# A gated cross-attention and mixture-of-experts kernel: a two-step scale for z, nine early tiles, another order in the eighth batch, and a rearranged prologue

## The chip, the cores and the metric

The kernel runs on one core of a Trainium2 chip. The metric is the device time of one execution in microseconds (us), the median of the timed runs.

## The reference

x has 8 batches of 512 tokens with 256 features, ctx_768 8 batches of 512 context tokens with 192. Cut to what matters:

```python
x = x + tanh(g_xattn) * xattn(layernorm(x, eps=1e-5), ctx_768)   # 4 heads of 64
x = x + tanh(g_ffn)   * ffn(layernorm(x, eps=1e-5))

def xattn(q, kv):                       # softmax(q k^T / 8) v, per head
    qh, kh, vh = heads(q @ Wq.T), heads(kv @ Wk.T), heads(kv @ Wv.T)
    return merge(softmax(qh @ kh.T * 64**-0.5) @ vh) @ Wo.T + bo

def ffn(x):                             # 8 experts, the best 2 of each token
    logits = _ln(x, eps=1e-6) * scale + bias, then @ router_w.T + router_b
    topw, topi = top_k(softmax(logits), 2); topw /= topw.sum()
    expert e:  gelu((_ln(x, eps=1e-6) * ls[e] + lb[e]) @ w1[e].T + b1[e]) @ w2[e].T + b2[e]
    return sum over the two experts of topw * expert(x)
```

In the second half a token is normalised twice in a row: once with eps 1e-5, and the result once more with eps 1e-6. With variance v the two together are one scale, (v + 1e-5)^-0.5 times (v/(v + 1e-5) + 1e-6)^-0.5.

## The kernel before, in words

PE is TensorE, DVE VectorE, ACT ScalarE, POOL GpSimd; SP is the queue that issues most of the DMAs. Every float32 product is made of float16 halves: a "high" half (a float16 copy, mostly on ScalarE) and a "low" half (what is left, mostly on VectorE), and three matmuls high x high, high x low, low x high. Each engine's program is written out by hand, and semaphores tie them together; each engine does its instructions in order.

**Prologue** (to about 28 us). PE first does 110 matmuls on ones (L1155), then the steps of the list FIRST: k0, k1, xT0, xT1, q0, q1, v0, v1 (a step is a half of a projection or of a transposition; `side` emits it on PE, ACT and DVE). `split_projection` (L1362 and L1364, DVE) makes the halves of a weight: k, q, v, and o behind the gates, ahead of the first row maxima. SP's `place` (L557) copies k's and q's halves inside the on-chip memory into the layout of the scores: eight DMAs for k, four for q. The router's bias takes two fp32 products on PE (L1164), and then come the first two `scores`. `residual` (POOL, L690) adds tanh(g)*bo to x. x statistics are `x_stats` (DVE, L1335), the scale of x `scale_of_x` (POOL, L678 to L681).

**Batches 0 to 7.** A batch has 16 units, one for each (token tile of 128, head). In unit u, PE transposes the probabilities of u (`turn`, L1134), makes the scores of u+2, does a side step if one belongs to the unit, and weighs the values with unit u-1's probabilities (`weigh`). DVE makes the row maximum of u+2 (L1647) and the low half of the turned probabilities (L1512), ACT the exponential of u+1 (L904) and the high half (L922). Beside these lie, by hand-written tables (`UNIT_OF`, `AT`, `ROUTE`, `LAST_*`):
- for the next batch, k, q, v and xT (units 2 to 13): xT's low halves are POOL's `turned_low` (L736), and q0 on PE waits for xT1's;
- for the batch before, its output projection (units 1 to 3), the statistics of the result (`z_statistics`, units 3 and 4, L1347 and L1352), the scale (`scale_of_z`, POOL, L699 to L708), the normalising (`normalise_z`, ACT, units 7 and 8, L867), zT, the router's logits (unit 12), the routing (12 small DVE steps by `ROUTE`), and in unit 15 the prefix of the counts, which `places` ends with a cast of the slots to int32 (L1438);
- POOL scatters rows to the experts' regions in DRAM (L728, 8 indirect DMAs) two batches later, scales w1 by 64 (L717) and makes its low half (L712);
- w2's 16 pieces: ACT's `w2_high` (L897), DVE's `w2_low` (L1547). Pieces 0 and 1 are done in batch 0 in units 13 and 14 (`FIRST_W2`), the others in batch 7 (`LAST_W2_HIGH`, `LAST_W2_LOW`) and behind it. A piece is loaded by SP when its buffer is free. The weights of batches 0 to 6 occupy the memory that w2 takes over.

Batch 7 has no next batch; its values stay float32. In its unit 14 PE turns the rows of the first expert tile, after three of the four `normalise` (L1655, L1657), and behind unit 15 the rest of its own side steps are done between the first expert tiles (`finish`).

**Experts.** 36 tiles of 256 rows: each turns its rows (`rows_turn`, L1178), normalises by the expert's scale (DVE, L1672), makes halves (ACT L908, DVE L1681), the hidden layer (`hidden`, 48 matmuls of 256 columns), Gelu (ACT L980), halves of it (ACT L993 or DVE L1699, and DVE L1701), and the second product (`back`, 48 matmuls). `finish_rows` (L1708 to L1727) applies the gate and GpSimd adds the rows to DRAM (L798). The first EARLY_TILES = 7 tiles are full ones that need no row of the last batch; in the tiles of SCALAR_HIGH ACT makes the high half. The next 7 are mixed tiles, which need the pad rows (SP, L619, eight DMAs, behind `tables` 2) and all scattered rows; then 4 pairs of half tiles, then the 18 late full tiles. DVE works out which tile has which expert: `plan_mixed` before tile 4, `plan_halves` before tile 5, `plan_late` before tile 6, each with a `plan` of 11 linked small steps. When the pairs are done, the accumulated rows are copied to `out`, and later tiles add there.

## Time and profile before

| | us |
|---|---|
| timed runs | 764.75, 765.27, 769.51 |
| median | 765.27 |
| the profiled execution | 769.73 |
| its span, first to last instruction | 768.0 |
| PE / DVE / ACT / POOL busy | 711.1 / 595.5 / 448.3 / 369.6 |
| mean granted clock of TensorE | 0.974 of 2.4 GHz |

Times of the rows count from the start of the span. The idle time in square brackets is that of the instruction's own engine just before it, with what ended it. Matmuls are pipelined: a row's length overlaps the next row's start, so a pace is read from starts.

### The profile page before, as it was taken

Reading aid. Unit: us, or ns where it says so; the run is one execution under the profiler, and the core shown is the slowest. Engines: PE = TensorE matmul, PEld = TensorE weight load, DVE = VectorE, ACT = ScalarE, POOL = GpSimd, SP = SyncE. Lnnn points to the kernel's source line nnn. Section 1 sums busy time; section 2 is a strip of 40 time slices with the busy share of each in tenths; the row PEclk is TensorE's granted clock in tenths of the full one; section 3 lists DMA queues with packets and bytes.
Section 4 is the critical chain, followed back from the end, with each engine's and each line's share of the span. In section 5 each row is a group of like instructions: output and inputs, shape, how many; then the busy total and the mean of one; then the engine's idle time right before and its main releaser. Section 6 shows DMA issues by size and latency. Waiting matters only on the chain.

```text
span 768.0 us, 22695 instructions
## 1 busy us (share of the span) xinstructions
PE 711.1 (93%) x7218; PEld 597.3 (78%) x7219; DVE 595.5 (78%) x1431; ACT 448.3 (58%) x905; POOL 369.6 (48%) x337
## 2 busy tenths in 40 slices
PE   8798989898989897888999899998999999999995
PEld 6566776767676766787888788998998899989984
DVE  6787999889898988877578877767777677777763
ACT  3687889888888886777665343344433333333321
POOL 3586547878888887434336332231330433223323
PEclk9898999999999999988999999999999999999998
DMA  8653444645454545564336422454227423222313
GB/s 230 199 144 98 111 132 123 176 124 174 122 176 114 157 106 184 187 194 162 81 54 183 73 51 48 97 140 125 44 50 254 69 42 55 45 52 41 55 16 40
DMA packets 68720, 86.92 MB, mean 113 GB/s; under 512 B 7200, under 2 KB 61728, under 8 KB 68448
## 3 DMA queue, kind: packets, MB, share of 16 engines
q1 hardware_dynamic: 55120, 67.63, 30.4%
q0 software_dynamic: 13520, 18.23, 13.7%
q8 instruction: 49, 0.80, 0.4%
q14 instruction: 31, 0.25, 0.1%
HBM read 44.25 MB, written 29.00 MB: 95 GB/s over the span
## 4 chain that ended last, share of the span: by engine, by line
PE 52%; POOL 16%; DVE 10%; issue 9%; ACT 8%; DMA 2%; DVEq 1%; ACTq 0%; POOLq 0%; SPq 0%
PE psum L1051 47%; POOL expert_rows L728 4%; POOL stage L717 3%; PE psum L1134 2%; ACT arena L904 2%; PE psum L1178 1%; POOL arena L685 1%; DVE arena L1547 1%; PE psum L1074 1%; POOL arena L736 1%; ACT arena L922 1%; DVE late L1701 1%; DMA out<-v_y,y_idx 1%; DVE v_z L1672 1%; DVE neg_max L1647 1%
## 5 line engine op out<-in xcount | busy, mean ns | idle before, releaser
L980 ACT ACTIVATE late<-psum,b_s 128x256 f32<-128x256 f32 (+1 forms) x320 | 124.9, 450 | 139.3 <-PE psum L1051 139.2
L1051 PE MATMUL psum<-arena,late 128*128 x1728 | 194.6, 273 | 1.0 <-DVE late L1701 0.6
L1051 PE MATMUL psum<-v_z,w_hi 128*128 128x256 f16 (+1 forms) x1248 | 186.9, 262 | 4.2 <-DVE v_z L1681 3.9
L1051 PEld LDWEIGHTS psum<-arena,late 128*128 128x128 f16 x1728 | 168.7, 98 | 21.2 <-issue 1.8
L1051 PE MATMUL psum<-v_z,w_lo 128*128 128x256 f16 x496 | 135.5, 273 | 0.0
L1051 PEld LDWEIGHTS psum<-v_z,w_hi 128*128 x1248 | 116.6, 98 | 17.4 <-issue 6.0
L798 POOL DMA_INDIRECT acc_rows<-v_y,y_idx x36 | 58.0, 1611 | 132.9 <-DVE v_y L1727 108.7
L798 POOL DMA_INDIRECT out<-v_y,y_idx x34 | 54.1, 1591 | 125.6 <-DVE v_y L1727 85.2
L1701 DVE TENSOR_TENSOR late<-late 128x512 f16<-128x512 f32 x144 | 98.5, 692 | 6.2 <-ACT late L993 2.1
L904 ACT ACTIVATE arena<-psum,neg_max 128x512 f32<-128x512 f32 x128 | 88.2, 690 | 11.8 <-DVE neg_max L1647 11.8
L1647 DVE TENSOR_REDUCE neg_max<-psum 128x1 f32<-128x512 f32 x128 | 87.1, 681 | 10.1 <-PE psum L1051 9.0
L1134 PE MATMUL psum<-ident,arena 128*128 128x128 f32 x512 | 83.2, 286 | 12.1 <-ACT arena L904 10.6
L1512 DVE TENSOR_TENSOR arena<-psum,arena 128x512 f16<-128x512 f32 x112 | 76.6, 684 | 16.0 <-ACT arena L922 15.5
L922 ACT ACTIVATE arena<-psum 128x512 f16<-128x512 f32 (+1 forms) x128 | 77.1, 602 | 7.6 <-PE psum L1134 7.4
L1051 PE MATMUL psum<-arena 128*128 128x512 f16 x256 | 78.9, 392 | 0.2 <-DMA arena<-arena 0.2
L908 ACT ACTIVATE v_z<-v_z 128x512 f16<-128x512 f32 x35 | 22.0, 630 | 91.0 <-DVE v_z L1672 91.0
L1699 DVE CAST late<-late 128x512 f16<-128x512 f32 x116 | 49.7, 428 | 28.7 <-ACT late L980 24.4
L1134 PEld LDWEIGHTS psum<-ident,arena 128*128 128x128 f32 x512 | 57.3, 145 | 17.5 <-ACT arena L904 12.5
L1051 PEld LDWEIGHTS psum<-v_z,w_lo 128*128 x496 | 48.7, 98 | 5.8
L1672 DVE TENSOR_SCALAR v_z<-psum,els_s,elb_s 128x256 f32<-128x256 f32 (+1 forms) x80 | 37.3, 513 | 16.9 <-issue 15.3
L1051 PEld LDWEIGHTS psum<-v_y,arena 128*128 128x128 f16 (+1 forms) x704 | 42.6, 120 | 9.4 <-issue 2.2
L717 POOL TENSOR_SCALAR stage<-stage 128x1024 f32<-128x1024 f32 x16 | 44.2, 2775 | 3.7 <-DMA stage<-in_w1T 3.0
(245 smaller groups left out, 1190.2 us busy)
## 6 DMA issues: line engine op xcount, KB each, us to landing
arena<-arena SPq DMA_DIRECT2D x96, 128.0 KB, 2.4
rows_r<-expert_rows SPq DMA_DIRECT2D x32, 260.0 KB
stage<-in_w1T SPq DMA_DIRECT2D x16, 512.0 KB, 5.9
arena<-in_x SPq DMA_DIRECT2D x8, 512.0 KB, 4.3
late<-in_x SPq DMA_DIRECT2D x8, 512.0 KB, 4.9
late<-in_w2T SPq DMA_DIRECT2D x8, 512.0 KB, 5.4
acc_rows<-late SPq DMA_DIRECT2D x8, 512.0 KB, 3.0
stage<-in_w2T SPq DMA_DIRECT2D x8, 512.0 KB, 5.2
```

Source lines behind the costliest of these rows:

```text
L717: pool.tensor_scalar(stage[s][:, :], stage[s][:, :], W_SCALE, None, ALU.mult).then_inc(stage_scaled, 1)
L798: pool.indirect_dma_start(to, bass.IndirectOffsetOnAxis(ap=y_idx[par][:, s:s + 1], axis=0), y_out[par][:, s, :], None, compute_op=ALU.add) ...
L904: act.activation(prob[t], bank_s[t], ACT.Exp, bias=neg_max[:, t:t + 1]).then_inc(exp_done, 1)
L922: act.activation(pT[t] if final else pT_hi[t], bank_t[t], ACT.Copy).then_inc(pT_hi_done, 1)
L980: last = act.activation(hid[:, m, cols], bank_h[m][:, cols], ACT.Gelu, bias=b1_s[:, bass.ds(e * HC + 2 * m + i, 1)], scale=1.0 / W_SCALE)
L1051: last = pe.matmul(dst, a, b_, start=start and i == 0, stop=stop and i == len(pairs) - 1)
L1134: last = pe.transpose(bank_t[t][:, k * P:(k + 1) * P], prob[t][:, k * P:(k + 1) * P], ident[:, :])
L1512: v.tensor_tensor(pT_lo[t], bank_t[t], pT_hi[t], ALU.subtract).then_inc(pT_lo_done, 1)
L1647: v.tensor_reduce(neg_max[:, t:t + 1], bank_s[t], AX.X, ALU.max, negate=True).then_inc(max_done, 1)
L1672: last = v.tensor_scalar(z_aff[:, c, s * wide:(s + 1) * wide], bank[:, c * TILE + s * wide:c * TILE + (s + 1) * wide], els_s[:, col], elb_ ...
L1699: v.tensor_copy(h_hi[h][:, cols], hid[:, m, :]).then_inc(h_hi_done, 1)
L1701: v.tensor_tensor(h_lo[h][:, cols], hid[:, m, :], h_hi[h][:, cols], ALU.subtract).then_inc(h_lo_done, 1)
```

## The change

The scale of z takes two linked steps where it took seven, and stands ahead of xT's low halves on POOL: (v + 1e-5)(v/(v + 1e-5) + 1e-6) is v(1 + 1e-6) + 1e-11. EARLY_TILES goes from 7 to 9, LATE_TILES from 18 to 16, SCALAR_HIGH to nine tiles; the plan is cut into five pieces. In batch 7 w2's pieces, the routing, the prefix and gap move; in batch 0 w2's pieces 0 and 1 move from units 13 and 14 to 7 and 9, and w1's high halves by one unit. In the prologue PE gets 24 and 40 matmuls on ones, q's copies are split by tokens, x statistics of batch 1 go behind q1, Wo's split behind the first two row maxima, and the residual of batch 0 behind ctx_low(1).

```diff
-SCALAR_HIGH = range(7)
-EARLY_TILES, SINGLE_TILES = 7, 3
-LATE_TILES, MIXED_TILES, PAIRS = 18, 7, 4
+SCALAR_HIGH = range(9)
+EARLY_TILES, SINGLE_TILES = 9, 3
+LATE_TILES, MIXED_TILES, PAIRS = 16, 7, 4
...
-              "z_stats": (3, 3, 4, 4), "o_norm": (5, 9, 14), "w1_first": (4, 5, 10, 11)}
-        LAST_O_NORM = (5, 9, 13)
-        LAST_W2_HIGH = {0: (2,), 2: (3,), 3: (4,), 4: (5,), 5: (6,), 6: (7,), 11: (8,), 12: (9,), 13: (10,), 14: (11, 12)}
-        LAST_W2_LOW = {1: (2,), 3: (3,), 4: (4,), 5: (5,), 6: (6,), 7: (7,), 12: (8,), 13: (9,), 14: (10, 11)}
-        FIRST_W2 = {13: 0, 14: 1}
+              "z_stats": (3, 3, 4, 4), "o_norm": (5, 9, 14), "w1_first": (5, 6, 11, 12)}
+        LAST_O_NORM, LAST_GAP = (5, 9, 13), 14
+        LAST_W2_HIGH = {0: (2,), 2: (3,), 3: (4,), 4: (5,), 5: (6,), 6: (7,), 9: (8,), 10: (9,), 11: (10,), 14: (11, 12)}
+        LAST_W2_LOW = {1: (2,), 3: (3,), 4: (4,), 5: (5,), 6: (6,), 7: (7,), 10: (8,), 11: (9,), 12: (10,), 14: (11,)}
+        FIRST_W2 = {7: 0, 9: 1}
...
+        LAST_ROUTE = {(12, 3): (0, 1, 2, 3), (13, 0): (4, 5, 6, 7), (13, 1): (8, 9, 10, 11)}
+        LAST_UNIT = {"prefix": 14}
...
+            def place_first_q():
+                q1 = [step for step in FIRST if step.name == "q1"][0]
+                sp.wait_ge(side_done, q1.k + 1)
+                settle(sp)
+                for toks, placed in ((slice(0, P), q_first_placed), (slice(P, S), q_placed)):
+                    for src in (two_hi["q"], two_lo["q"]):
+                        row = 0 if src is two_hi["q"] else HD
+                        for i in range(2):
+                            sp.dma_start(q_st[0][row:row + HD, i:HEADS:2, toks], src[i * HD:(i + 1) * HD, :, toks]).then_inc(placed, 16)
...
-            place(FIRST, "q", 0)
+            place_first_q()
...
-                link(z_step, c + 1, pool.tensor_scalar(rs[:, 2, :], var, LN_EPS, None, ALU.add))
-                link(z_step, c + 2, pool.tensor_tensor(rs[:, 3, :], rs[:, 2, :], half[:, :], ALU.pow))
-                link(z_step, c + 3, pool.tensor_tensor(rs[:, 4, :], rs[:, 3, :], rs[:, 3, :], ALU.mult))
-                link(z_step, c + 4, pool.tensor_tensor(rs[:, 5, :], rs[:, 4, :], var, ALU.mult))
-                link(z_step, c + 5, pool.tensor_scalar(rs[:, 5, :], rs[:, 5, :], LN2_EPS, None, ALU.add))
-                link(z_step, c + 6, pool.tensor_tensor(rs[:, 6, :], rs[:, 5, :], half[:, :], ALU.pow))
-                link(z_step, c + 7, pool.tensor_tensor(rs[:, 7, :], rs[:, 3, :], rs[:, 6, :], ALU.mult))
+                link(z_step, c + 1, pool.tensor_scalar(rs[:, 2, :], var, 1.0 + LN2_EPS, LN_EPS * LN2_EPS, ALU.mult, ALU.add))
+                link(z_step, c + 2, pool.tensor_tensor(rs[:, 7, :], rs[:, 2, :], half[:, :], ALU.pow))
                 pool.tensor_tensor(rs[:, 9, :], rs[:, 8, :], rs[:, 7, :], ALU.mult).then_inc(z_scale_ready, 1)
...
             scale_of_x(1)
-            pool.wait_ge(gates_done, 1)
-            residual(0)
...
                 if not final:
                     ctx_low(b + 1)
+                    if b == 0:
+                        pool.wait_ge(gates_done, 1)
+                        residual(0)
...
+                if b > 0:
+                    scale_of_z(b - 1)
                 for step in steps_of(b):
                     if step.kind == "xT":
                         turned_low(step)
-                if b > 0:
-                    scale_of_z(b - 1)
...
-                    if u == AT["gap"] and not first:
+                    if u == (LAST_GAP if final else AT["gap"]) and not first:
...
                 if u == 0:
                     pe.wait_ge(k_placed, K_DMAS * (b + 1))
+                    if b == 0:
+                        pe.wait_ge(q_first_placed, Q_DMAS)
+                if u == (HEADS if b == 0 else 0):
                     pe.wait_ge(q_placed, Q_DMAS * (b + 1))
...
                 side(step, 0, 0)
+                if step.name == "xT1":
+                    fill(FILL_X)
+            fill(FILL_Q)
...
             scores(0, 1, 0)
-            pe.wait_ge(proj_lo, 4)
             pe.wait_ge(rbias_done, 1)
...
                 if step.name == "xT1":
                     split_projection("v", wv_hi, wv_lo)
+                if step.name == "q1":
                     for j in range(NT_TOK):
                         x_stats(1, j)
...
-            split_projection("o", wo_hi, wo_lo)
             v.wait_ge(dve, 13)
...
                         rows_low(0)
-                        w2_low(PROBS - 1)
...
             row_max(1, 1)
+            split_projection("o", wo_hi, wo_lo)
             over_batches(v, batch)
...
             normalise(B - 1, NT_TOK - 1, (B - 1) % 2)
+            w2_low(PROBS - 1)
             rows_scale(1, 1, expert_of(1))
...
             plan_mixed()
             tile(4, 0)
+            plan(FULL_TILES, HALVES_AT, gone[:, 0:1], TILE, big, big_weight)
+            v.wait_ge(tables, 3)
+            tile(5, 1)
             plan_halves()
-            tile(5, 1)
+            tile(6, 0)
+            plan(HALVES_AT, SLOTS, gone[:, 0:1], P, half_left, half_weight)
+            v.wait_ge(tables, 4)
+            tile(7, 1)
             plan_late()
-            tile(6, 0)
+            tile(8, 0)
```

`fill(n)` is n matmuls of ones (128 x 128 x 128) into the bank of the first turn, as in the warming loop (WARMING 110, FILL_X 24, FILL_Q 40). The two `plan` calls and waits leave `plan_mixed` and `plan_halves`. PROBS is 14, so PROBS - 1 is w2's piece 13.

## Rows read from the trace of the kernel before

**Rows 1.** The page, busy time of each engine.
```profile
PE 711.1 (93%) x7218; PEld 597.3 (78%) x7219; DVE 595.5 (78%) x1431; ACT 448.3 (58%) x905; POOL 369.6 (48%) x337
```

**Rows 2.** Windows: stretch and length; busy PE, PEld, DVE, ACT, POOL; clock; DMA.
```profile
16.00:17.00 1.00, 1.00 (x4) 0.30 (x2) 0.57 (x3) 0.00 (x0) 0.00 (x0) 0.50 0.90 214
68.00:70.00 2.00, 2.00 (x10) 1.47 (x9) 1.15 (x4) 1.78 (x3) 1.20 (x1) 0.50 0.61 217
326.00:328.00 2.00, 2.00 (x10) 1.66 (x8) 1.05 (x3) 1.82 (x4) 1.42 (x2) 0.50 0.34 82
```

**Rows 3.** Timeline of the prologue: start, length, engine, line, out and in, count.
```profile
1.10 8.16 PE L1155 MATMUL psum<-ones 128*128 128x128 f16 x110 [1.10 <-DVE one L1321]
15.12 4.44 PE L1051 MATMUL psum<-arena,wqo 128*128 128x512 f16 x12 [1.88 <-DVE arena L1472]
20.22 0.69 DVE L1465 SCALAR_TENSOR_TENSOR arena<-psum,arena 128x512 f16<-128x512 f32 x1 [1.13 <-ACT arena L856]
25.31 2.71 DVE L1364 SCALAR_TENSOR_TENSOR wqo<-stage,wqo 128x512 f16<-128x512 f32 x1
25.40 1.81 PE L1051 MATMUL psum<-arena 128*128 128x512 f16 x4 [0.24 <-DMA arena<-arena]
28.73 1.28 ACT L904 ACTIVATE arena<-psum,neg_max 128x512 f32<-128x512 f32 x2 [3.97 <-DVE neg_max L1647]
```

**Rows 4.** Timeline of batch 0's last units.
```profile
61.27 1.23 DVE L1547 SCALAR_TENSOR_TENSOR arena<-late,arena 128x1024 f16<-128x1024 f32 x1 [2.08 <-ACT arena L897]
61.87 0.66 PE L1134 MATMUL psum<-ident,arena 128*128 128x128 f32 x4 [1.07 <-ACT arena L904]
67.23 0.84 PE L1051 MATMUL psum<-v_z,arena 128*128 128x65 f16 x12 [1.29 <-DVE arena L1512]
```

**Rows 5.** Timeline of batch 5 around the scale of z.
```profile
235.14 0.38 DVE L1352 BATCH_NORM_AGGREGATE mv<-stats 128x2 f32<-128x6 f32 x4 [0.16 <-DVE stats L1347]
235.16 2.26 POOL L736 TENSOR_TENSOR arena<-rows_r,arena 128x512 f16<-128x512 f32 x2
237.39 0.19 POOL L699 TENSOR_TENSOR rs<-mv,minus 128x4 f32<-128x4 f32 x1
239.28 0.20 POOL L702 TENSOR_TENSOR rs<-rs 128x4 f32<-128x4 f32 x1 [0.18 <-POOL rs L701]
239.23 1.46 PE L1051 MATMUL psum<-arena,wqo 128*128 128x512 f16 x6
242.29 1.09 ACT L867 ACTIVATE rows_b<-late,rs 128x256 f32<-128x256 f32 x2 [0.88 <-POOL rs L707]
```

**Rows 6.** Timeline of batch 7 around the scale of z.
```profile
317.64 0.19 POOL L699 TENSOR_TENSOR rs<-mv,minus 128x4 f32<-128x4 f32 x1 [8.79 <-DVE mv L1352]
323.64 1.09 ACT L867 ACTIVATE rows_b<-late,rs 128x256 f32<-128x256 f32 x2 [2.02 <-POOL rs L707]
325.36 0.66 PE L1134 MATMUL psum<-ident,arena 128*128 128x128 f32 x4 [2.35 <-ACT arena L904]
```

**Rows 7.** Timeline at the end of batch 6.
```profile
299.98 2.63 DVE L1438 CAST slot_i<-slot_f 128x8 int32<-128x8 f32 x1
300.22 2.35 POOL L690 TENSOR_TENSOR late<-late,tanh_bo 128x1024 f32<-128x1024 f32 x1
```

**Rows 8.** Chain of waits in the expert part: start, length, engine, tile, line.
```profile
389.36 0.44 PE psum L1178 x4
...
448.80 0.44 PE psum L1178 x4
...
460.15 10.48 PE psum L1051 x96
```

**Rows 9.** Timeline between batch 7 and the experts.
```profile
341.98 1.06 ACT L897 ACTIVATE arena<-late 128x1024 f16<-128x1024 f32 x1 [1.02 <-DMA late<-in_w2T]
342.94 0.58 ACT L922 ACTIVATE arena<-psum 128x512 f32<-128x512 f32 x1
349.82 1.94 PE L1074 MATMUL psum<-ident,late 128*128 128x128 f32 x8 [3.13 <-DVE late L1657]
```

**Rows 10.** Timeline of PE, tile 7's row turn.
```profile
425.38 0.63 PE L1178 MATMUL psum<-ident,rows_r 128*128 128x128 f32 x4 [2.16 <-issue]
```

35 lines of the change are left out of this document (19 added, 16 removed).

## The prediction

> **What bounds the kernel now.** I read the page first, then the windows with the granted clock, the timeline of each engine through the prologue, one steady batch and batch 7, and the chain of waits for the expert part. The page shows TensorE (PE) busy for 93% of the span [rows 1], so an edit pays where PE stands still or runs at the slow level of its clock, and nowhere else. From PE's timeline I took each group's start and subtracted start and pace of the group before; the waits that are left lie in five places, and the change touches all five. In the expert part the back products of two tiles follow each other at a fixed 10.91 us (449.24, which is 448.80 plus 0.44, to 460.15), except between tiles 4 and 9 [rows 8].
>
> The sum below is made against the profiled execution, 769.73 us (span 768.0 and 1.7 around it). It lies 4.5 us above the median of the three timed runs, 765.27, so I apply the gain to the median.
>
> **Prologue.** (a) PE idles from 13.2 to 15.1, then does q0 and q1 in 4.44 us at the low level: the window 16 to 17 grants 0.50, that is 1.2 GHz [rows 2, 3]. At 2.4 GHz the same twelve 512-column matmuls take 2.6 us (six take 1.3 us in the steady batch, 239.23 to 240.52 [rows 5]). The 24 fill matmuls cost 24 x 8.16/110 = 1.8 us [rows 3], just the idle gap, so they delay nothing and q1 ends 1.6 to 1.8 us earlier. Batch 1's x statistics (four of 0.35, and their aggregation) leave VectorE's way between the q halves, so q1's low half, now at 20.22 [rows 3], comes at about 19.1. (b) q's copies are four issues of 0.65 us on SP, behind k's eight, which end at about 19.1: no earlier start is possible. Splitting q makes eight issues; the first four carry 128 tokens and land by about 23.5, the other four (2.6 us more of SP) push batch 1's ctx load from 23.7 to 24.4. (c) The 40 fills (3.0 us) follow v1, end at 23.3, where the router's bias matmuls can start, and keep the clock. Scores then start at about 24.0, not 25.40 [rows 3], and at the full level. (d) Wo's split stands in front of the first row maximum: its second half takes 2.71 us from 25.31 [rows 3] where the same form takes 0.69 for q1, because GpSimd's residual addition runs beside it. Behind the maxima it costs only what follows them (1.1 us). Row maximum at 24.6, exponential at 25.3 against 28.73 [rows 3]. But ctx(1) lands at about 28.2, ScalarE reads it in unit 0, and so unit 2's exponential is only about 3.1 us earlier. (e) residual(0) goes behind ctx_low(1) on GpSimd: 2.4 us ahead of w1's scaling and xT's low halves. Those ended at 42.3 with PE's q0 at 44.6; both now stand near 41.6, cost 0.2. Prologue: -2.9, bounds -4 (the low level of the clock, which holds until 32.6 now, shortens too) and 0 (ctx(1), w1's loads and GpSimd's queue hold PE at q0 as before).
>
> In batch 7 a short cast takes 2.63 us where GpSimd's residual addition starts beside it [rows 7]; the stretched Wo row in the prologue is of the same kind. The Trainium skill's page "SBUF — State Buffer", section "Who interferes with whom", says that a VectorE instruction with two SBUF inputs and a GpSimd instruction that reads SBUF lock each other out for the whole instruction. By that rule, the trace agrees: both stretched rows read two on-chip operands or cast beside such an addition. It speaks against one edit: the moved w2_low(0) would meet GpSimd's w1 subtraction in unit 7 and end up to its 2.1 us later, which would make the sum -10.6 instead of -12.7.
>
> **Batch 0.** The two w2 pieces leave units 13 and 14, where VectorE starts w2_low(0) only at 61.27 after 2.08 us of waiting for ScalarE and PE then has three waits of 1.07 to 1.39 us (61.87 to 67.23, 3.8 together), and the clock halves until about 73 [rows 2, 4]. They go to units 7 and 9. There VectorE has almost no gap (busy from 41 to 55), and w2_low must wait for ScalarE, which must first wait for PE's q0. I walked units 7 to 12 by the durations (start to start: maximum 0.60, low half 0.60, w2_high 0.95, w2_low 1.13): PE falls 3.3 us back by unit 12. Units 12 to 15 and batch 1's slow start give back 5 to 6 us. Net -1.5, bounds +3 (nothing recovered but the clock) and -5 (the added work is hidden).
>
> **z scale.** Before: seven linked steps, 237.39 to 242.26, and ScalarE's normalising waits 0.88 us for the last [rows 5]. Five of them go, 2.8 us; the short chain is the piece from 237.39 to 239.48 [rows 5], 2.1 us. But it also moves ahead of xT's two low halves (2.26 us [rows 5]), and has to wait for the z statistics, which end at 235.52. So: 235.7 + 2.1 + 2.3 = 240.1 for xT1's low half, and PE's q0 needs it at 239.23 [rows 5]. That is a new PE wait of 0.9 us. Queued behind q0 on PE: the weighing, the next turn, all of it; on GpSimd behind the scale: xT low, w1_low (not urgent). In batches 3 to 6 ScalarE gets q0 0.9 us later and its normalising starts at 242.3 as before: old wait and new wait cancel, 0 each. In batches 1 and 2 there was no old wait for GpSimd, so +0.9 each. Sum +1.9; bounds -4 (if q0's wait does not show, 0.9 in four batches is won) and +5.5 (0.9 in all six batches).
>
> **Batch 7.** It has no xT, so the short chain pays in full: the chain starts at 317.64, and ended at 323.6; now at 319.8. ScalarE's wait of 2.02 us goes [rows 6], and PE's wait of 2.35 before unit 9's turn shrinks to about 0.5. After that wait the clock halves (326 to 328 at 0.50 [rows 2]); half of that loss, 1.0 us, should go. -3.0, bounds -1.5 and -4.
>
> The 2.63 us cast in front of batch 7 [rows 7] I leave: residual(6) starts 11.31 us after zT1's low half by GpSimd's own work, which stays, and VectorE's pace to the cast stays too. The spread of the timed runs (764.75 to 769.51) may be this coincidence coming and going.
>
> **Into the experts.** w2_low 8 to 10 leave units 12 to 14 for 10 to 12, w2_low(13) goes behind the last normalise, the prefix is one unit earlier. VectorE so gets rid of w2_low(13), 1.1 us, and of two or three more pieces ahead of the normalise that releases oT0 at 349.82, after 3.13 us of PE's waiting [rows 9]. What is late next: w2_high(12) waited for its DMA until 341.98 [rows 9]; that load is queued on SP behind the two row loads, which wait for zT1's low half, itself now 0.95 us later on ScalarE; then gap (0.85) comes ahead of the last copy, 342.94 before, about 344.3 now. The weighing (slow clock, 1.7), normalise 0.6 and hand-over put oT0 at 346.8 against 349.82 on that clock: -3.0, bounds -0.5 (if gap and the load eat it) and -5.5.
>
> **Nine early tiles, plan in smaller pieces.** Row turns of tile 4 at 389.36 and tile 9 at 448.80: 59.44 for five tiles of 10.91, so 4.9 lost; 0.6 is the prefix and its hand-over, 4.3 are waits [rows 8]. The largest is 2.16 at 425.38 [rows 10]: tile 7's rows are loaded behind the pad DMAs. Now tile 9 is the first such, needed 22 us later, with the pads sent about 7 us later: covered. The rest are VectorE's plan chunks of 6.2, 4.8 and 2.9 us; they become five of at most 3.5, and with 6.5 of its own per tile VectorE stays below 10.91. Cost of ScalarE's high halves in tiles 7 and 8: 2 us more in an engine that is half idle, nothing on the path. acc's copy to out starts two tiles later, with sixteen tiles behind it. -4.2, bounds -1 and -4.6.
>
> **Sum.** -2.9 - 1.5 + 1.9 - 3.0 - 3.0 - 4.2 = -12.7 against 769.73, 757.0; on the median 765.27 that is 752.6, and I say 753.
>
> **Rivals.**
> 1. *New waits eat the rest.* VectorE in batch 0 is full; w2_low there may be locked out by GpSimd's w1 subtraction (2.1 us each), and q0 waits 0.9 us in all six batches. For it: the full timeline of VectorE in units 6 to 10, the arithmetic of z statistics and q0. Against: units 13 to 15 have room. Price: batch 0 +3 instead of -1.5 and z +5.5 instead of +1.9, so +8: 761.
> 2. *More is won.* q0's wait does not show, the clock stays up through batch 0 and before the experts: -3.5 (batch 0), -3 (z), -1 (transition): 745. Against: 240.1 against 239.23 is close but clear.
> 3. *Only the expert part answers.* The prologue is bound by ctx(1)'s landing and the transition by the w2 load, so that these starts slide: -4.2 - 3.0 + 1.9: 760.
> 4. *Slower.* The lock on VectorE's casts becomes regular. In batches 2 to 5 GpSimd's next SBUF addition, ctx_low, starts 2.4 us behind the slot cast. If VectorE comes 2.2 us late relative to GpSimd, now freer, each of five batches pays 2.6 us, and as in batch 7 some 1.9 us of slow clock behind it: 5 x 4.5 = 22.5 less 12.7: 775. It decides from that 2.2 us on. Against: the phase is fixed by zT1, and the cast came 11.24 to 11.30 us after it in five batches.
>
> **Chances.** The forecast (749 to 757.5) 0.58; rival 1 0.15; rival 2 0.13; rival 3 0.11; rival 4 0.03. Range 746 to 761, which leaves out most of rival 4, the better half of rival 2 and a corner of rival 1. This kernel is measured to about 1%, 7.7 us, so the limit is 757.6: the forecast and rival 2 lie below it, and a corner of rivals 1 and 3: faster 0.76, same 0.21, slower 0.03.
>
> **What would show it.** Right: first exponential of the scores near 25.3; q0 and q1 at 0.22 us a matmul; a PE wait near 0.9 us ahead of q0 in batches 1 to 6, released by GpSimd, and none of ScalarE's on the z scale; in batch 7 the scale ready 2.4 us behind the statistics; oT0 about 3 us earlier behind zT1; row turns of tiles 4 to 9 a plain 10.91 apart. Wrong: no wait ahead of q0; gaps of 2 us and the low clock in units 8 to 12 of batch 0 (rival 1); a slot cast above 2 us in batches 1 to 5 (rival 4); a wait at tile 9's row turn.

## The result, and the profile after

The changed kernel takes 763.85 us (median of 15 runs, 761.44 to 767.27), the kernel before 770.97 in the 15 runs beside it: the ratio is 0.9918, with a 95% interval of 0.9901 to 0.9935, some 6.3 us less (the two medians are 7.1 us apart). The three runs that I had seen had a median of 765.27. My 753.0 on that was a ratio of 0.984, so about half of the forecast gain came, and 763.85 lies above my range of 746 to 761. The two profiled executions differ by 7.4 us (769.73 and 762.32), and their traces show where.

The page after, busy time of each engine (against [rows 1]):

```profile
PE 708.9 (93%) x7282; PEld 596.1 (78%) x7283; DVE 591.8 (78%) x1423; ACT 451.8 (59%) x913; POOL 359.2 (47%) x297
```

PE has 64 matmuls more (the fills) and is busy for less time, since more of it is at the full clock (the mean granted clock is 0.988, 0.974 before). To place the rest I took the same instruction of PE in both timelines, at seven points, and subtracted. Negative is earlier after the change. These are single executions, and their starts differ: xT's turn in the prologue, ahead of all points, is 0.95 us later in the changed kernel's (13.15 against 12.20).

| up to | before | after | lead | this stretch | forecast |
|---|---|---|---|---|---|
| q0 in batch 0 | 44.60 | 43.28 | -1.32 | -1.3 | -2.9 |
| xT1 in batch 1 | 76.51 | 74.46 | -2.05 | -0.7 | -1.5 |
| xT1 in batch 6 | 268.62 | 268.27 | -0.35 | +1.7 | +1.9 |
| zT0 in batch 7 | 328.27 | 324.56 | -3.71 | -3.4 | -3.0 |
| row turn of tile 4 | 389.19 | 383.53 | -5.66 | -2.0 | -3.0 |
| row turn of tile 11 | 470.47 | 461.38 | -9.09 | -3.4 | -4.2 |
| row turn of tile 35 | 737.00 | 729.36 | -7.64 | +1.4 | 0 |

So every sign was right save in the last stretch, for which I had forecast nothing, and no single term explains the miss: the prologue is 1.6 short, batch 0 0.8, the way into the experts 1.0, the early tiles 0.8, and 1.4 is given back late.

Prologue of the changed kernel, timeline (against [rows 3]; the columns are start, length, engine, line, operation, out and in, count, and what ended the idle time before):

```profile
14.07 1.50 PE L1173 MATMUL psum<-ones 128*128 128x128 f16 x24
16.23 2.75 PE L1062 MATMUL psum<-arena,wqo 128*128 128x512 f16 x12 [0.66 <-DVE arena L1494]
19.65 0.69 DVE L1487 SCALAR_TENSOR_TENSOR arena<-psum,arena 128x512 f16<-128x512 f32 x1 [0.60 <-ACT arena L865]
20.44 5.53 SPq L570 DMA_DIRECT2D arena<-arena  x8
25.79 1.02 PE L1062 MATMUL psum<-arena 128*128 128x512 f16 x4 [0.81 <-DMA arena<-arena]
28.08 0.69 DVE L1386 SCALAR_TENSOR_TENSOR wqo<-stage,wqo 128x512 f16<-128x512 f32 x1
35.36 5.53 POOL L725 TENSOR_SCALAR stage<-stage 128x1024 f32<-128x1024 f32 x2
43.28 1.46 PE L1062 MATMUL psum<-arena,wqo 128*128 128x512 f16 x6 [0.39 <-POOL arena L744]
```

The fills did their work: q0 and q1 take 2.75 us instead of 4.44, and Wo's row is down from 2.71 to 0.69. But the first scores start at 25.79, not at 24.0 (25.40 before). Their q copies start at 20.44, as q1's low half comes at 19.65 and not at 19.1; the eight issues take 0.69 us each; and the first four, of 32 KB each, land 2.2 us after their issue (median), where k's, of 128 KB, take 2.3. And q0 now waits for GpSimd, whose w1 scaling starts at 35.36 (34.52 before).

Windows of the changed kernel (against [rows 2]; stretch and length, busy PE, PEld, DVE, ACT, POOL, granted clock, DMA):

```profile
16.00:17.00 1.00, 0.77 (x4) 0.42 (x5) 0.96 (x3) 0.00 (x0) 0.00 (x0) 1.00 0.82 233
54.00:56.00 2.00, 2.00 (x10) 1.14 (x9) 1.84 (x7) 0.00 (x0) 1.66 (x1) 0.51 1.11 220
68.00:70.00 2.00, 1.25 (x16) 0.78 (x14) 1.82 (x5) 1.90 (x4) 1.10 (x1) 1.00 0.80 232
326.00:328.00 2.00, 1.45 (x14) 1.31 (x13) 1.97 (x5) 2.00 (x4) 1.15 (x1) 1.00 0.76 263
332.00:336.00 4.00, 4.00 (x38) 3.56 (x34) 3.54 (x7) 3.15 (x5) 1.87 (x1) 0.57 0.71 194
```

All three stretches that were at 0.50 are at 1.00 now, but two new ones are low: 54 to 56 in batch 0 and 332 to 336 in batch 7, each behind waits of PE. In the kernel before, both had the full clock:

```profile
54.00:56.00 2.00, 1.73 (x31) 1.21 (x27) 1.96 (x4) 1.81 (x3) 1.75 (x4) 1.00 0.94 202
332.00:336.00 4.00, 4.00 (x52) 3.69 (x51) 2.94 (x6) 4.00 (x8) 3.36 (x2) 1.00 0.51 180
```

The first waits are those of the moved w2 pieces (against [rows 4]):

```profile
43.10 4.22 POOL L720 TENSOR_TENSOR w_lo<-stage,w_hi 128x1024 f16<-128x1024 f32 x2
46.35 2.05 DVE L1568 SCALAR_TENSOR_TENSOR arena<-late,arena 128x1024 f16<-128x1024 f32 x1 [1.35 <-ACT arena L906]
50.67 0.52 PE L1062 MATMUL psum<-v_z,arena 128*128 128x65 f16 x12 [2.11 <-DVE arena L1534]
```

Batch 5 around the scale of z (against [rows 5]), then batch 7 (against [rows 6]) and the end of batch 6 ([rows 7]), timeline of the changed kernel:

```profile
237.32 0.20 POOL L715 TENSOR_TENSOR rs<-rs 128x4 f32<-128x4 f32 x1 [0.18 <-POOL rs L714]
237.47 2.28 POOL L744 TENSOR_TENSOR arena<-rows_r,arena 128x512 f16<-128x512 f32 x2
239.89 1.45 PE L1062 MATMUL psum<-arena,wqo 128*128 128x512 f16 x6 [0.76 <-POOL arena L744]
241.97 1.08 ACT L876 ACTIVATE rows_b<-late,rs 128x256 f32<-128x256 f32 x2
...
299.57 2.62 DVE L1460 CAST slot_i<-slot_f 128x8 int32<-128x8 f32 x1
299.80 2.36 POOL L703 TENSOR_TENSOR late<-late,tanh_bo 128x1024 f32<-128x1024 f32 x1
303.48 0.63 PE L1085 MATMUL psum<-ident,late 128*128 128x128 f32 x4 [3.13 <-DVE late L1674]
...
317.22 0.19 POOL L712 TENSOR_TENSOR rs<-mv,minus 128x4 f32<-128x4 f32 x1 [8.79 <-DVE mv L1374]
321.08 1.08 ACT L876 ACTIVATE rows_b<-late,rs 128x256 f32<-128x256 f32 x2
330.85 0.66 PE L1148 MATMUL psum<-ident,arena 128*128 128x128 f32 x4 [1.06 <-ACT arena L913]
345.42 1.06 PE L1085 MATMUL psum<-ident,late 128*128 128x128 f32 x8 [0.78 <-DVE late L1674]
```

The reader is to see four things: the scale is ready long before ScalarE wants it, but xT's low halves now stand behind it and PE waits 0.76 us at q0 (0.75 to 0.77 in batches 1 to 6); ScalarE's two waits on the scale are gone; the cast is still there (2.62 us, 2.63 before), with PE's 3.13 us behind it; and oT0 waits 0.78 us instead of 3.13.

In the chain of waits of the expert part (start, length, engine, tile, line, against [rows 8]) tiles 6 to 9 follow each other at 10.92 us:

```profile
406.02 0.44 PE psum L1198 x4
...
416.94 0.44 PE psum L1198 x4
...
438.77 0.44 PE psum L1198 x4
```

### The profile page after: what moved, and what is told of

The parts are those of the page before. It is cut to its first block, busy times and chain, and to the rows that moved or that the text cites. A ratio compares the mean times of both kernels' runs of the same rounds, so it can differ in the third digit from the quotient of the medians.

```text
span 760.6 us, 22693 instructions
## 1 busy us (share of the span) xinstructions
PE 708.9 (93%) x7282; PEld 596.1 (78%) x7283; DVE 591.8 (78%) x1423; ACT 451.8 (59%) x913; POOL 359.2 (47%) x297
## 4 chain that ended last, share of the span: by engine, by line
PE 48%; POOL 13%; DVE 12%; issue 10%; ACT 9%; DMA 5%; DVEq 1%; SPq 0%; POOLq 0%; ACTq 0%
PE psum L1062 45%; POOL expert_rows L736 4%; POOL arena L744 2%; DMA rows_r<-expert_rows 2%; DVE neg_max L1664 2%; ACT arena L913 2%; DVE arena L1534 2%; ACT arena L931 1%; PE psum L1198 1%; POOL arena L698 1%; POOL late L703 1%; PE psum L1148 1%; POOL rs L693 1%; DMA acc_rows<-v_y,y_idx 1%; DMA out<-v_y,y_idx 1%
## 5 line engine op out<-in xcount | busy, mean ns | idle before, releaser
L807 POOL DMA_INDIRECT acc_rows<-v_y,y_idx x40 | 65.3, 1633 | 147.8 <-DVE v_y L1745 123.3
L807 POOL DMA_INDIRECT out<-v_y,y_idx x30 | 47.2, 1572 | 111.7 <-DVE v_y L1745 70.6
L913 ACT ACTIVATE arena<-psum,neg_max 128x512 f32<-128x512 f32 x128 | 88.5, 692 | 12.6 <-DVE neg_max L1664 12.6
L1148 PEld LDWEIGHTS psum<-ident,arena 128*128 128x128 f32 x512 | 56.7, 144 | 12.9 <-ACT arena L913 9.6
L1717 DVE CAST late<-late 128x512 f16<-128x512 f32 x108 | 46.4, 430 | 24.9 <-ACT late L989 20.7
```

Of the source, the lines that this page charges most:

```text
L807: pool.indirect_dma_start(to, bass.IndirectOffsetOnAxis(ap=y_idx[par][:, s:s + 1], axis=0), y_out[par][:, s, :], None, compute_op=ALU.add) ...
L913: act.activation(prob[t], bank_s[t], ACT.Exp, bias=neg_max[:, t:t + 1]).then_inc(exp_done, 1)
L1148: last = pe.transpose(bank_t[t][:, k * P:(k + 1) * P], prob[t][:, k * P:(k + 1) * P], ident[:, :])
L1717: v.tensor_copy(h_hi[h][:, cols], hid[:, m, :]).then_inc(h_hi_done, 1)
```

## The experiments

All are edits of the changed kernel unless said otherwise, timed in five rounds against the kernel before. The ratio in each is to the kernel before; the changed kernel's is 0.9918. The kernel before had medians of 769.85 to 771.80 us in the different sessions, so ratios are compared and not times. "By the trace" is the start of the same PE instruction in two profiled executions.

**1. The scale of z behind xT again, with two linked steps.**

```diff
-                if b > 0:
-                    scale_of_z(b - 1)
                 for step in steps_of(b):
                     if step.kind == "xT":
                         turned_low(step)
+                if b > 0:
+                    scale_of_z(b - 1)
```

> The changed kernel with one thing undone: GpSimd's z scale (now four instructions) stands behind xT's two low halves again. The changed kernel is 0.9918 of the one before (-6.3 us). Theory A, the order and not the number of steps is what costs: TensorE's wait of 0.75 to 0.77 us ahead of q0 in batches 1 to 6 goes, the scale is ready at about 239.7 in batch 5, before ScalarE's normalising wants it (241.4), so ScalarE has no wait either, and up to 6 x 0.76 = 4.6 us are won: 3 to 4.6 us faster than the changed kernel, ratio 0.986 to 0.988. Rival B, the batch's 38.7 us are set by VectorE and ScalarE elsewhere and the 0.76 is only idle time that moves: no wait at q0, but zT's first turn still 38.7 to 38.8 apart, 0 to 1 us, ratio 0.990 to 0.992.

Measured: 758.92 us, ratio 0.9849 (0.9822 to 0.9876). Batch 5:

```profile
231.55 2.27 POOL L744 TENSOR_TENSOR arena<-rows_r,arena 128x512 f16<-128x512 f32 x2
235.46 1.46 PE L1062 MATMUL psum<-arena,wqo 128*128 128x512 f16 x6
235.64 0.20 POOL L715 TENSOR_TENSOR rs<-rs 128x4 f32<-128x4 f32 x1 [0.18 <-POOL rs L714]
237.54 1.08 ACT L876 ACTIVATE rows_b<-late,rs 128x256 f32<-128x256 f32 x2
```

PE has no wait at q0, and ScalarE none either, as the scale is ready at 235.8 and used at 237.5. The time from oT1 of one batch to oT1 of the next is 37.8 us (from 183.70 to 221.46) where the changed kernel takes 38.7 (186.26 to 224.95): 0.9 us in each of six batches, 5.4 us at oT0 of batch 7 (298.11 against 303.48). By the ratios the move back wins 0.7%, 5.3 us, a little more than theory A said; by the traces 4.3 us are left at oT0 behind the last batch and 3.5 at the last tile. Theory A holds; the wait at q0 lay on the path.

**2. The short scale alone**, on the kernel before: the two linked steps at the old place.

```diff
-            X_STEPS, Z_STEPS = 2, 7
+            X_STEPS, Z_STEPS = 2, 2
...
-                link(z_step, c + 1, pool.tensor_scalar(rs[:, 2, :], var, LN_EPS, None, ALU.add))
...
-                link(z_step, c + 7, pool.tensor_tensor(rs[:, 7, :], rs[:, 3, :], rs[:, 6, :], ALU.mult))
+                link(z_step, c + 1, pool.tensor_scalar(rs[:, 2, :], var, 1.0 + LN2_EPS, LN_EPS * LN2_EPS, ALU.mult, ALU.add))
+                link(z_step, c + 2, pool.tensor_tensor(rs[:, 7, :], rs[:, 2, :], half[:, :], ALU.pow))
```

> The kernel before with one edit alone: z's scale in two linked steps instead of seven, where it stood, behind xT's low halves. Theory A, the steps and not the place are what the z part of the change is worth: ScalarE's wait of 0.88 us goes and the period of batches 3 to 6 falls from 38.8 to 39.0 to 37.8 (4 us in all), batch 1 and 2 stay as they were, and batch 7 gains the 3 us that the changed kernel gained there: 7 us faster than the kernel before, ratio 0.990 to 0.992, as much as the whole change. Rival B, without the other edits batch 7's gain is lost before the first expert tile as its lead was before: 4 us, ratio 0.994 to 0.996.

Measured: 764.41 us, ratio 0.9905 (0.9879 to 0.9932). Batch 3 takes 37.9 us (149.71 to 187.57) where it took 39.0 (147.76 to 186.77). This edit alone does as much as the whole change. So in the changed kernel the other parts won no more than the move of the scale lost: from here to experiment 1's 0.9849, which has all of them but the move, they are worth 0.6%, some 4 us.

**3. Batch 0's w2 pieces back in units 13 and 14.**

```diff
-              "z_stats": (3, 3, 4, 4), "o_norm": (5, 9, 14), "w1_first": (5, 6, 11, 12)}
+              "z_stats": (3, 3, 4, 4), "o_norm": (5, 9, 14), "w1_first": (4, 5, 10, 11)}
-        FIRST_W2 = {7: 0, 9: 1}
+        FIRST_W2 = {13: 0, 14: 1}
```

> The changed kernel with batch 0's two w2 pieces back in units 13 and 14 and w1's pieces back in units 4, 5, 10, 11. Theory A, the move is worth nothing because the low halves (2.05 and 1.89 us in the changed kernel, 1.1 where nothing runs beside them) meet GpSimd's w1 work in their new place: from batch 0's first score maximum to batch 1's first zT turn the time is as in the changed kernel within 0.5 us, and so is the whole, ratio 0.991 to 0.993. Rival B, the step of my forecast: the move is worth 1.5 us, ratio 0.994. Rival C, the locked rows cost more than the old place did: 1 to 2 us faster than the changed kernel, ratio 0.989 to 0.990, with low halves of 1.1 us.

Measured: 768.34 us, ratio 0.9970 (0.9951 to 0.9988), slower than all three theories said. By the trace xT1 of batch 1 is 3.0 us later (77.43 against 74.46), though the first scores start 0.5 us earlier (25.33). GpSimd has a large part in it:

```profile
56.27 1.06 ACT L947 ACTIVATE w_hi<-stage 128x1024 f16<-128x1024 f32 x1 [1.95 <-POOL stage L725]
57.95 0.65 PE L1148 MATMUL psum<-ident,arena 128*128 128x128 f32 x4 [2.80 <-ACT arena L913]
```

ScalarE reaches w1's pieces with the prologue's lead, and GpSimd has not scaled them yet: waits of 1.08, 0.90 and 1.95 us. The waits behind the late w2 pieces are back too (1.40 us at 66.64 and 1.27 at 69.51). So w1's move by one unit, which I had not costed, was a needed part of the edit; how much is w1's and how much w2's was not tried apart. My theory A was wrong; the new order in batch 0 is worth about 3 us by the trace, and some 4 by the ratios.

**4. The first residual addition back ahead of batch 0.**

```diff
             scale_of_x(1)
+            pool.wait_ge(gates_done, 1)
+            residual(0)
...
-                    if b == 0:
-                        pool.wait_ge(gates_done, 1)
-                        residual(0)
```

> The changed kernel with GpSimd's first residual addition back ahead of batch 0 (it then runs at about 24.7 to 27.1, before Wo's split). Theory A, the 2.4 us of that addition stand on GpSimd's way to w1's first two pieces and to xT's low half, and hold batch 0: w1's scaling starts at 33.0 instead of 35.36, TensorE's q0 starts 0.4 us or more earlier than 43.28 with no wait for GpSimd, w1_low ends at about 45 so that the w2 low half at 46 takes 1.2 instead of 2.05 us, and TensorE's wait of 2.11 at 50.67 falls to about 1.2; 1.5 to 3 us faster than the changed kernel, ratio 0.988 to 0.990. Rival B, w1's pieces come by DMA no earlier than 35, so nothing moves: same as the changed kernel, 0.991 to 0.993. Rival C, the addition now stretches rows of VectorE ahead of the first maximum: scores' exponential later than 27.15, no gain.

Measured: 762.52 us, ratio 0.9894 (0.9858 to 0.9930), an interval that holds the changed kernel's ratio too, so the trace has to decide:

```profile
24.75 2.35 POOL L703 TENSOR_TENSOR late<-late,tanh_bo 128x1024 f32<-128x1024 f32 x1 [0.46 <-DVE tanh_bo L1512]
33.24 5.54 POOL L725 TENSOR_SCALAR stage<-stage 128x1024 f32<-128x1024 f32 x2
46.01 1.23 DVE L1567 SCALAR_TENSOR_TENSOR arena<-late,arena 128x1024 f16<-128x1024 f32 x1 [0.80 <-ACT arena L905]
49.50 0.52 PE L1061 MATMUL psum<-v_z,arena 128*128 128x65 f16 x12 [1.28 <-DVE arena L1533]
```

GpSimd is 2.1 us earlier, its w1_low ends at 45.6 (in the changed kernel it runs to 47.32), and the w2 low half that starts behind it takes 1.23 us instead of 2.05. PE's wait falls from 2.11 to 1.28. xT1 of batch 1 is 1.8 us earlier (72.62 against 74.46), with xT's turn at nearly the same time (13.06 and 13.15). By the trace theory A holds. The second low half, which took 1.89 us in the changed kernel, takes 1.22 here (51.94), though it still runs beside a scaling of w1 (50.87 to 53.64).

**5. q copied whole in the prologue.**

```diff
-            place_first_q()
+            place(FIRST, "q", 0)
...
-                    if b == 0:
-                        pe.wait_ge(q_first_placed, Q_DMAS)
-                if u == (HEADS if b == 0 else 0):
```

> The changed kernel with the first q copied whole again: four issues on SyncE instead of eight, all waited for before the first scores. Theory A, the split wins nothing and costs 2.7 us of SyncE: the first four issues take as long as the whole four, so the first scores start within 0.3 us of the changed kernel's 25.79, the ctx load is issued at about 23.4 instead of 26.09, ScalarE reads it without waiting, GpSimd's ctx_low starts 0.4 to 1 us earlier, and q0 of batch 0 is 0.4 to 1 us earlier; ratio 0.990 to 0.9915. Rival B, my forecast's step (the split's 128 rows land earlier): the first scores 1 us or more later than 25.79, 0.5 to 1.5 us slower, ratio 0.9925 to 0.994.

Measured: 763.07 us, ratio 0.9903 (0.9866 to 0.9939), by itself no answer. In the trace all that follows xT has to be counted from xT's turn, at 12.42 here and at 13.15 in the changed kernel: the first scores come 12.9 us behind it (25.28) against 12.6 (25.79), and ScalarE's wait of 0.44 us for the ctx piece is gone; xT1 of batch 1 comes 60.8 us behind it (73.17) against 61.3 (74.46). In these two traces the split wins 0.2 us at the scores and loses more than that again in batch 0; the difference between them isn't shown by the times.

**6. The old order of the last batch**: `LAST_W2_HIGH`, `LAST_W2_LOW`, the routing, the prefix, the gap and w2_low(12) as before.

```diff
-        LAST_W2_HIGH = {0: (2,), 2: (3,), 3: (4,), 4: (5,), 5: (6,), 6: (7,), 9: (8,), 10: (9,), 11: (10,), 14: (11, 12)}
+        LAST_W2_HIGH = {0: (2,), 2: (3,), 3: (4,), 4: (5,), 5: (6,), 6: (7,), 11: (8,), 12: (9,), 13: (10,), 14: (11, 12)}
...
-        LAST_UNIT = {"prefix": 14}
+        LAST_UNIT = {"prefix": 15}
...
```

> The changed kernel with the whole of the last batch's old order: w2's high and low pieces 8 to 12, the routing, the prefix and the gap in their old units. Theory A, the moved pieces cost TensorE 1.3, 1.8 and 1.5 us of waits in units 9 to 11 and that eats what they spare before the first expert tile: zT's first turn of batch 7 as before, no waits above 0.7 in units 9 to 11, but oT0 behind the batch waits 2 to 3 us instead of 0.78; in sum the row turn of tile 2 falls 0 to 1 us behind the changed kernel's, ratio 0.991 to 0.993. Rival B, my forecast's step: the new order is worth 3.0 us, ratio 0.9955 to 0.996. Rival C, the old order is better with the short z chain: 1 us or more faster.

Measured: 764.34 us, ratio 0.9922 (0.9897 to 0.9948), the changed kernel's within the uncertainty, while the trace shows the row turn of tile 2 2.1 us later (361.73 against 359.63), and 2.8 us later when it is counted from oT0 of batch 7 (302.81 and 303.48), up to which the two kernels are the same. The waits of units 9 to 11 are gone and oT0's is back:

```profile
346.07 1.94 PE L1085 MATMUL psum<-ident,late 128*128 128x128 f32 x8 [3.17 <-DVE late L1675]
```

The window 332 to 336 is at the full clock here. The timing is theory A's, the one trace is nearer to B. That the new order wins between 0 and 2.8 us is as far as it goes.

**7. Seven early tiles and the plan in its three long pieces.**

```diff
-SCALAR_HIGH = range(9)
-EARLY_TILES, SINGLE_TILES = 9, 3
-LATE_TILES, MIXED_TILES, PAIRS = 16, 7, 4
+SCALAR_HIGH = range(7)
+EARLY_TILES, SINGLE_TILES = 7, 3
+LATE_TILES, MIXED_TILES, PAIRS = 18, 7, 4
...
             plan_mixed()
-            tile(4, 0)
             plan(FULL_TILES, HALVES_AT, gone[:, 0:1], TILE, big, big_weight)
             v.wait_ge(tables, 3)
-            tile(5, 1)
+            tile(4, 0)
             plan_halves()
-            tile(6, 0)
             plan(HALVES_AT, SLOTS, gone[:, 0:1], P, half_left, half_weight)
             v.wait_ge(tables, 4)
-            tile(7, 1)
+            tile(5, 1)
             plan_late()
-            tile(8, 0)
+            tile(6, 0)
```

> The changed kernel with the expert part as it was: seven early tiles, ScalarE's high halves for seven, the plan in its three long pieces. Theory A, the nine tiles are worth what their row turns show (tiles 4 to 11 take 77.85 us in the changed kernel and 81.28 before, 3.4 less, of which the later copy of the result gives 0.8 back): row turns 4 to 11 again about 81.3 apart with a wait near 2.2 at tile 7, and the kernel 2.5 to 3.5 us slower than the changed one, ratio 0.995 to 0.9965. Rival B, the pads are now sent earlier beside the rest and the wait at tile 7 is gone by itself: 0 to 1 us slower, ratio 0.992 to 0.993. Rival C, nine tiles cost as much behind tile 11 as they win ahead of it: no difference.

Measured: 766.21 us, ratio 0.9951 (0.9928 to 0.9974), 2.5 us slower (theory A). Tiles 4 to 11 take 81.45 us (385.88 to 467.33) against 77.85, and the wait of [rows 10] is back, here with a name:

```profile
422.22 0.63 PE L1198 MATMUL psum<-ident,rows_r 128*128 128x128 f32 x4 [2.33 <-DVE tile_row L1598]
410.56 0.17 DVE L1598 SCALAR_TENSOR_TENSOR tile_row<-tab 128x7 int32<-128x7 f32 x1
405.52 10.03 SPq L632 DMA_DIRECT2D expert_rows<-pad_rows  x8
419.23 7.71 SPq L584 DMA_DIRECT2D rows_r<-expert_rows  x3
```

The name misleads. PE waits there for the third step of the semaphore `tables`, and VectorE ended the third table at 410.73. The one that ends at 422.02, just ahead of PE, is the fourth; in the kernel before PE starts at 425.38, before the fourth ends (425.46). PE also waits for the load of tile 7's rows, which SP issues at 419.23 (PE starts 3.0 us later, 3.5 in the kernel before), after 1.4 us of waiting for the pads to land. The landing of that load isn't in the trace, but this fits what I had read from [rows 10]: tile 7's rows are loaded behind the pad DMAs. How the 2.5 us divide between the two more early tiles and the shorter plan pieces was not tried.

**8. The stores of batch 7 ahead of the residual addition**, so that it can't meet the slot cast.

```diff
                 else:
-                    residual(b - 1)
                     scatter(b - 2, (0,))
+                    residual(b - 1)
```

> The changed kernel with one swap on GpSimd at the head of batch 7: the four row stores that need the slots go first, then the residual addition of batch 6, which so can't run beside VectorE's slot cast. Theory A, the 2.62 us cast is the addition's doing and lies on the path: the cast takes under 0.5 us, TensorE's wait of 3.13 us ahead of oT0 in batch 7 falls to 0.3 to 0.8, its clock stays up behind it, and the kernel is 3 to 4.5 us faster than the changed one, ratio 0.986 to 0.988. Rival B, the cast shrinks but the lead is lost again behind it (the addition now at 305 holds out0 or locks other VectorE rows): 0 to 1 us, ratio 0.990 to 0.992. Rival C, the cast stays at 2.6 us: the addition isn't its cause.

Measured: 763.72 us, ratio 0.9906 (0.9882 to 0.9930).

```profile
299.38 0.18 DVE L1460 CAST slot_i<-slot_f 128x8 int32<-128x8 f32 x1
300.85 0.63 PE L1085 MATMUL psum<-ident,late 128*128 128x128 f32 x4 [0.68 <-DVE late L1674]
302.06 1.21 POOL L736 DMA_INDIRECT expert_rows<-rows_w,slot_i  x1 [2.47 <-DMA expert_rows<-rows_b,slot_i]
307.08 2.37 POOL L703 TENSOR_TENSOR late<-late,tanh_bo 128x1024 f32<-128x1024 f32 x1
309.60 0.75 DVE L1475 SCALAR_TENSOR_TENSOR late<-psum,gxw,late 128x512 f32<-128x512 f32 x1 [3.83 <-POOL late L703]
```

The cast takes 0.18 us and PE is 2.6 us ahead (300.85 against 303.48), so the addition was the cause of the long cast. But the first store waits 2.47 us for older stores, the addition ends at 309.45, VectorE waits 3.83 us for it at out0, and the lead is gone. One wait took the place of another.

**9. The addition behind the cast, ahead of the stores.**

```diff
                 else:
+                    pool.wait_ge(rows_ready, b - 1)
                     residual(b - 1)
                     scatter(b - 2, (0,))
```

> The changed kernel with one wait more on GpSimd at the head of batch 7: the residual addition of batch 6 waits for VectorE's slot cast, and the four row stores follow it as in the changed kernel. In the run with the stores first the cast took 0.18 instead of 2.62 us and oT0 came 2.6 us earlier, but VectorE then waited 3.83 us at out0 for the addition, which ended at 309.45. Theory A, that wait is all that ate the gain: here the addition ends at about 302.2, out0 is at about 307.5 without a wait, and the kernel is 2.5 to 4 us faster than the changed one, ratio 0.986 to 0.9885. Rival B, batch 7 is bound by something else that starts no earlier (w2's loads at 331 to 334, GpSimd's stores): the lead is gone by the first expert tile again, 0 to 1 us, ratio 0.990 to 0.992.

Measured: 759.70 us, ratio 0.9850 (0.9815 to 0.9886).

```profile
299.15 0.18 DVE L1461 CAST slot_i<-slot_f 128x8 int32<-128x8 f32 x1
299.42 2.35 POOL L703 TENSOR_TENSOR late<-late,tanh_bo 128x1024 f32<-128x1024 f32 x1
300.61 0.63 PE L1086 MATMUL psum<-ident,late 128*128 128x128 f32 x4 [0.68 <-DVE late L1675]
```

GpSimd starts the addition right behind the cast, and hardly later than it was free (its last store ended at 299.36). oT0 of batch 7 is at 300.61 instead of 303.48, and behind the batch oT0 is at 342.13 instead of 345.42: 3.3 us, kept. Theory A holds.

**10. Experiments 1, 4 and 9 together.**

> The changed kernel with three edits together: z's scale behind xT's low halves, the first residual addition ahead of batch 0, the residual addition of batch 6 behind the slot cast. By their traces, from start to oT0 behind the last batch, they gave 4.3, 2.3 and 3.3 us of lead over the changed kernel. Theory A, each lies at its own place on TensorE's way and they add up: 9 to 10 us faster than the changed kernel, periods of 37.8 us in batches 2 to 6, q0 of batch 0 without a wait, oT0 of batch 7 without a wait over 1 us; ratio 0.978 to 0.982, about 755. Rival B, they compete (the later z scale falls on the earlier w1 work in batch 0 and 1, the last batch's order gives back a third of the lead): 5 to 7 us, ratio 0.983 to 0.986.

Measured: 752.88 us, ratio 0.9779 (0.9755 to 0.9803). The row turn of tile 35 is at 718.24 against 729.36, 11.1 us earlier. By the ratios the three single edits win 0.7, 0.2 and 0.7%, and all three 1.4%, so they add up as far as the intervals can tell; at the last tile the single traces give 3.5, 2.6 and 3.3 us, 9.4 in all. That 752.88 is the time that I had forecast for the change is chance: these edits were not part of it, and the kernel before had a median of 771.80 beside them and not the 765.27 that I started from.

**11. The same with q copied whole** (the edit of 5).

> The three edits and q copied whole in the prologue. Theory A, q's split wins 0.2 us at the first scores and holds the ctx load by 2.6 us, for which ScalarE waits 0.7 us in unit 0; with GpSimd now on the way of batch 0 less than before, the load matters less: 0 to 0.6 us faster than the three edits alone, more than these runs can tell; in the trace ScalarE's wait of 0.4 to 0.7 us at the ctx piece is gone. Rival B, with the split the first turn is earlier and nothing else binds: 0.2 to 0.5 us slower than the three edits alone.

Measured: 751.25 us, ratio 0.9744 (0.9722 to 0.9765), the fastest kernel of the study, 19.8 us less than the one before. Its interval overlaps with that of 10, so the difference between the two isn't shown. The whole copy is at least no loss.

**12. The same as 10 with w2's pieces 8 to 10 one unit later in the last batch.**

```diff
-        LAST_W2_HIGH = {0: (2,), 2: (3,), 3: (4,), 4: (5,), 5: (6,), 6: (7,), 9: (8,), 10: (9,), 11: (10,), 14: (11, 12)}
-        LAST_W2_LOW = {1: (2,), 3: (3,), 4: (4,), 5: (5,), 6: (6,), 7: (7,), 10: (8,), 11: (9,), 12: (10,), 14: (11,)}
+        LAST_W2_HIGH = {0: (2,), 2: (3,), 3: (4,), 4: (5,), 5: (6,), 6: (7,), 10: (8,), 11: (9,), 12: (10,), 14: (11, 12)}
+        LAST_W2_LOW = {1: (2,), 3: (3,), 4: (4,), 5: (5,), 6: (6,), 7: (7,), 11: (8,), 12: (9,), 13: (10,), 14: (11,)}
```

> The three edits and in the last batch w2's pieces 8, 9 and 10 one unit later (high halves in units 10, 11 and 12 instead of 9, 10 and 11, low halves one behind). Theory A, TensorE's waits of 1.3, 1.8 and 1.5 us in units 9 to 11 come of ScalarE holding q high piece and zT copies of one unit together, so one unit later they shrink by 1 to 2 us and unit 12's routing takes less than that back: 0.5 to 1.5 us faster than the three edits alone by the trace. Rival B, VectorE is full from unit 8 to 14 whatever the order, and the pieces now meet the routing, so the prefix and oT0 are later by 0.5 to 2 us: slower than the three edits alone.

Measured: 752.19 us, ratio 0.9758 (0.9738 to 0.9779), the same as 10 within the uncertainty. In the trace PE's waits ahead of the turns of units 9 and 10 (0.55 and 1.06 us in 10) shrink to one of 0.88, the prefix waits 2.76 us instead of 2.58, and the last tile's row turn is at 718.26 against 718.24. Inconclusive at this size: it moves waits and wins none.

## Why the prediction was wrong

**Prologue, -2.9 forecast, -1.3 found.** Fills, clock and Wo's split came as forecast by the trace; no run took them out. Two steps failed. "The first four carry 128 tokens and land by about 23.5": they landed for scores at 25.79, and the first exponential came at 27.15, not at 25.3. I had let the landing shrink with the bytes; it took 2.2 us with 32 KB and 2.3 with 128 KB. "Both now stand near 41.6, cost 0.2" for the first residual addition: w1's scaling and xT's low halves ended at 43.1, PE's q0 waited 0.39 us for them, and experiment 4 gets 1.8 us back by taking the addition out of their way. A part of the difference is no part of the change: in this execution scale_of_x ended 1.1 us late (below), and counted from xT's turn the lead at q0 is 2.3 us and not 1.3.

**Batch 0, -1.5 forecast, -0.7 found.** The walk through the units left out that GpSimd is there too. The two low halves took 2.05 and 1.89 us, not the 1.23 of [rows 4], where they met w1's subtraction and scaling; experiment 4, where the first has no subtraction beside it, brings them to 1.23 and 1.22. I had weighed just this with the rule of the Trainium skill's page "SBUF — State Buffer", section "Who interferes with whom": a VectorE instruction with two SBUF inputs and a GpSimd instruction that reads SBUF lock each other out; it counts casts among the instructions that can take both ports. By that rule, the trace agrees for GpSimd's subtraction and addition: the first low half, begun at 46.35, ended at 48.40, 1.1 us behind the subtraction (47.32), and in experiments 8 and 9 the cast took 0.18 us where it had taken 2.62 with the addition beside it. For the scaling, which reads SBUF too, the traces differ from the lock "for the whole instruction" that the same section of the Trainium skill speaks of: a low half begun 0.22 us behind the scaling's start took 1.89 us (changed kernel), one begun 1.07 us behind it took 1.22 (experiment 4), and the scaling took 2.77 both times. I put the price of that lock (2.1 us) into a sentence beside the sum and not into the sum. The other step that was missed points the other way: the late w1 pieces spared ScalarE waits of up to 1.95 us (experiment 3), so the new order itself is worth about 3 us with the new prologue, and the move of the addition took some 1.8 of that away.

**z scale, +1.9 forecast, +1.7 found.** The step held as written: a new wait of 0.9 us ahead of q0 (0.76 by the trace), released by GpSimd in all six batches, that cancels with the old one in batches 3 to 6 and costs 0.8 in 1 and 2 (twice 0.9 is 1.8, not the 1.9 that I wrote). It was the only part that I forecast to lose, and it is where most was to be had: with the same short chain at the old place, 5 us (experiment 1).

**Batch 7, -3.0 forecast, -3.4 found.** The scale was ready 2.3 us behind the statistics (317.03 to 319.34) and the clock stayed up at 326 to 328. That the 2.63 us cast would stay was right; that there was nothing to win at it was not (experiment 9). My guess that it comes and goes between runs fell: in all nine traces of kernels without an edit against it the cast took 2.62 to 2.64 us and PE waited 3.12 to 3.15 behind it.

**Into the experts, -3.0 forecast, -2.0 found.** The step "w2_low 8 to 10 leave units 12 to 14 for 10 to 12" was costed as relief only. In units 9 to 11 they brought PE waits of up to 1.06 us, and the clock at 0.57 in 332 to 336; with the old order both are gone (experiment 6). w2_high(12), whose load I held for the next limit, had no wait.

**Nine early tiles, -4.2 forecast, -3.4 found, and +1.4 behind them.** The tiles stand at the forecast 10.92 us from tile 6 on. Tile 9's row turn has no wait, as forecast. What is left is, beside 0.5 us in tiles 4 and 5, a wait of 0.76 us in tile 10, as long as the one that was there before in tile 8 (0.77 at 443.39); the chain of waits of the changed kernel shows VectorE's last plan, 3 us from 446.0 to 449.0, in front of it:

```profile
446.06 0.18 DVE cum L1585
...
456.13 5.41 PE psum L1062 x48
```

Of the +1.4, 0.4 are larger waits in the pairs, and 0.8 lie where the result is copied to `out`: from tile 23 to tile 25 it is 1.4 us more than two tiles should take, and 0.6 at the same place before (tiles 21 to 23). With seven tiles (experiment 7) it was 1.4 as well and with the short scale alone 2.6, so it doesn't follow the nine tiles. Tile 24's row turn waits 0.61 us for its row load there (608.59); why was not tried and stays open.

The times of rivals 1 and 3 (761 and 760) were nearest. Rival 1 had the lock on the low halves right and its size wrong (q0's wait cost no more than forecast); rival 3 had a mechanism that didn't come, as the prologue and the way into the experts did answer. The common error in prologue and batch 0 was GpSimd: the first residual addition, w2's low halves and w1's pieces I costed by the queue that they stand in, and not by whom they wait for or meet on the way. Of the 5.1 us between forecast (-12.7) and traces (-7.6), 2.4 lie there, 1.0 before the experts, 0.8 in the early tiles and 1.4 behind them, less 0.6 that the scale and batch 7 gave more.

## What to carry to other kernels

When a chain gets shorter, leave it where it stood at first and measure that alone; here the shortened chain at its old place gave as much as the whole change, and moving it ahead of urgent work cost 5 us. For each instruction that is moved on VectorE or GpSimd, look up what the other runs at the new time, and put that price into the sum (here 0.7 to 2.4 us for one instruction). If a stretched instruction is on the path, a wait that starts the other one just behind it can be enough: here it cost next to nothing and won 3.3 us by the trace, while pushing the other one behind its queue's stores made it late for its own reader. When the profile names one releaser of a wait for several semaphores, check that the value waited for was not reached long before, as at tile 7.
